# Ten late token tiles reach the last layer's first expert by products with slot tables, and the seams between stages are reordered

**Trace summary.** One profiled execution on the slowest core, in us unless ns is written; L12 is line 12 of the kernel. 1 busy time (PEld: TensorE's weight loads), 2 busy tenths in 40 slices (PEclk: granted clock), 3 DMA queues, 4 the chain that ended last, 5 costly groups with the idle time before them and its releaser, 6 DMA issues.

```text
span 880.2 us, 15545 instructions
## 1 busy us (share of the span) xinstructions
PE 841.5 (96%) x6008; PEld 658.2 (75%) x6008; DVE 462.7 (53%) x1240; ACT 326.6 (37%) x628; POOL 216.7 (25%) x246
## 2 busy tenths in 40 slices
PE   8999999999999997989999999988999999999996
PEld 7876576578888875667777777755778778988885
DVE  3875875300133217567777777766998886000000
ACT  3334111212231323456455545645454441112221
POOL 1212341021243310000001301113665126121212
PEclk9999999999999999999999999999999999999999
DMA  7134701052464456000000000000000012445441
GB/s 241 33 136 154 256 1 51 25 214 104 139 234 131 116 153 243 1 2 1 2 2 1 2 1 2 2 1 1 1 2 1 25 48 92 127 151 171 168 152 22
DMA packets 33972, 70.63 MB, mean 80 GB/s; under 512 B 9314, under 2 KB 24042, under 8 KB 29035
## 3 DMA queue, kind: packets, MB, share of 16 engines
q1 hardware_dynamic: 27033, 59.93, 19.1%
q0 software_dynamic: 6144, 8.31, 4.9%
q10 hardware_dynamic: 722, 1.39, 0.4%
HBM read 54.98 MB, written 14.80 MB: 79 GB/s over the span
## 4 chain that ended last, share of the span: by engine, by line
PE 87%; DVE 7%; ACT 2%; DVEq 2%; issue 2%; POOLq 0%; POOL 0%; ACTq 0%
PE banks L641 79%; DVE small L2048 2%; PE banks L1154 2%; PE banks L1233 2%; PE banks L981 1%; PE banks L788 1%; PE banks L1168 1%; PE banks L1047 1%; ACT arena L1516 1%; PE banks L1192 1%; DVE arena L1661 1%; ACT arena L1335 1%; PE banks L737 1%; DVE small L1646 0%; ACT arena L1531 0%
## 5 line engine op out<-in xcount | busy, mean ns | idle before, releaser
L1335 ACT ACTIVATE arena<-banks 128x512 f32<-128x512 f32 (+4 forms) x185 | 107.0, 597 | 171.4 <-PE banks L788 37.6
L641 PE MATMUL banks<-arena 32*120 32x256 f32 (+6 forms) x1808 | 156.0, 373 | 7.8 <-DVE small L2048 4.8
L641 PEld LDWEIGHTS banks<-arena 32*120 32x120 f32 (+5 forms) x1808 | 97.4, 161 | 36.3 <-issue 16.5
L641 PE MATMUL banks<-ffw,arena 128*128 128x256 f32 (+2 forms) x640 | 117.3, 338 | 0.0
L641 PE MATMUL banks<-arena,ew 128*128 128x256 f32 x512 | 115.8, 385 | 1.4 <-ACT arena L1335 1.4
L641 PE MATMUL banks<-ew,arena 128*128 128x256 f32 x512 | 113.2, 379 | 0.0
L641 PEld LDWEIGHTS banks<-arena,ew 128*128 128x128 f32 x512 | 99.0, 194 | 15.8 <-ACT arena L1335 2.0
L641 PEld LDWEIGHTS banks<-ew,arena 128*128 128x128 f32 x512 | 96.3, 190 | 12.4
L641 PEld LDWEIGHTS banks<-ffw,arena 128*128 128x128 f16 (+1 forms) x640 | 84.5, 135 | 23.8 <-issue 2.4
L2048 DVE TENSOR_REDUCE small<-banks 128x16 f32<-128x1920 f32 x32 | 69.0, 2158 | 23.3 <-PE banks L641 23.2
L1531 ACT ACTIVATE arena<-banks,mcol 120x2048 f32<-120x2048 f32 x32 | 63.1, 1973 | 16.0 <-PE banks L641 16.0
(11 more groups left out here) (246 smaller groups left out, 1294.9 us busy)
## 6 DMA issues: line engine op xcount, KB each, us to landing
ew<-in_w SPq DMA_DIRECT2D x32, 1024.0 KB, 7.2
xrow<-arena SPq DMA_DIRECT2D x1, 2064.0 KB, 22.2
arena<-xrow SPq DMA_DIRECT2D x8, 258.0 KB, 4.2
zrow<-arena SPq DMA_DIRECT2D x8, 256.0 KB, 2.2
ffw<-in_shared SPq DMA_DIRECT2D x2, 1024.0 KB, 6.9
acc<-x SPq DMA_DIRECT2D x4, 512.0 KB, 3.5
ffw<-in_tern SPq DMA_DIRECT2D x2, 1024.0 KB, 7.7
out<-x SPq DMA_DIRECT2D x8, 256.0 KB, 2.0
```

The source lines that it names most:

```text
L641: return pe.matmul(o, l, r, start=a, stop=b)
L1335: return nc.scalar.activation(o, i_, ACT.Copy)
```

**Starting point.**

| what | value |
|---|---|
| median of 3 runs | 880.34 us (879.66 to 882.14) |
| the profiled execution | 881.88 us, its span 880.2 us |
| TensorE (PE) busy | 841.5 us, 96% of the span |
| VectorE (DVE) busy | 462.7 us, 53% |
| ScalarE (ACT) busy | 326.6 us, 37% |
| GpSimd (POOL) busy | 216.7 us, 25% |
| mean granted TensorE clock | 0.99 |
| PE's share of the chain that ended last | 87% (DVE 7%, ACT 2%) |
| last layer's attention and gate | from about 674 us to 743 us |
| last layer's experts | from 759.4 us to the end |

**Reference program.**

```python
def reference(...):
    x = x + tanh(g_xattn[0]) * L0_xattn(layernorm(x), ctx)      # one head
    x = x + tanh(g_ffn[0])   * L0_ffn(layernorm(x))             # experts pick tokens, and a shared one
    x = x + tanh(g_xattn[1]) * L1_xattn(layernorm(x), ctx)      # 16 heads
    x = x + tanh(g_ffn[1])   * L1_ffn(layernorm(x))             # spectral product
    x = x + tanh(g_xattn[2]) * L2_xattn(layernorm(x), ctx)      # 16 heads
    x = x + tanh(g_ffn[2])   * L2_ffn(layernorm(x))             # ternary weights, gelu, layernorm
    x = x + tanh(g_xattn[3]) * L3_xattn(ctx, layernorm(x))      # one head
    x = x + tanh(g_ffn[3])   * L3_ffn(layernorm(x))             # below
    return x

def L3_ffn(x, wg, w1, w2):        # 2048 tokens of 256, 8 experts, C = 256 slots each
    gates = softmax(x2d @ wg); idx = argmax(gates)
    mask = one_hot(idx)
    loc = cumsum(mask, axis=0) - 1          # rank of a token within its expert
    mask = mask * (loc < C)
    ...
    dispatched = einsum('szfc,szm->zfcm', dispatch, xr)    # token rows into slots
    h = relu(einsum('ecm,emh->ech', di, w1))               # 256 -> 1024
    eo = einsum('ech,ehm->ecm', h, w2)                     # 1024 -> 256
    return einsum('szfc,zfcm->sm', combine, eo)
```

**Change tried.**

- Last layer: the first expert's rows are no longer read back after all tokens have landed. The rows of the first six tiles (the first group) are scattered and read back as before, as soon as these six have landed, and are transposed into two PSUM banks by accumulating products with the identity. For each of the ten later tiles a table of 128 tokens x 256 slots is made, which has 1 where a token's slot is that column; TensorE adds tile-transposed times table to the same two banks. ScalarE makes the tables of tiles 6 to 13 (abs of the difference, then relu of one minus it), VectorE those of 14 and 15.
- All ten later tiles are still scattered, for the seven other experts, whose rows are read when they have landed. The second expert's transposes are put inside the second product of the first expert.
- Ranks, slots and exponentials of the second and third group come earlier in the loop. Fill products of 14 and 15 before two gate turns, of 9 before the last ranks, and of 40 and 5 before the experts go; one of 10 is new.
- Layer 0: the transposes of the first expert's rows go between the turns of the weights and the folding products, and two waits are moved.
- The multi-head attention of layers 1 and 2: the first keys, values and queries, and the products of the ternary part's bias rows are reordered; the keys and values of step 1 use another PSUM bank. At its end one VectorE normalisation (with its in-order place) goes behind the first tiles of the ternary part, and the first statistics come before the last addition to x.

```diff
-FILL = {0: {0: 6}, 3: {5: 6, 6: 14, 7: 15}}
+FILL = {0: {0: 6}, 3: {5: 6}}
 GROUPS = [(0, 3), (3, 5), (5, 7), (7, 8)]
+EARLY = 2 * GROUPS[0][1]
...
+        late = c.take((NT - 2 - EARLY) * CAP, "p (i n) -> p i n", i=NT - 2 - EARLY)
+        assert c.at <= 14272
+        c.at = 18906
+        latest = c.take(2 * CAP, "p (i n) -> p i n", i=2)
+        slot256 = Mf[:, 0, :]
...
+        def kv(v):
+
+            return 5 if v == 1 else 6
...
-            sp.wait_ge(gt["moved"], 16 * NT)
+            sp.wait_ge(gt["moved"], 16 * EARLY)
             rows_of = xrow[0:T, :].rearrange("(e t p) n -> p e t n", p=P, t=TB)
-            for e in range(E):
-                sp.dma_start(G3[:, e, :, :], rows_of[:, e, :, :]).then_inc(ex["rows" if e else "rows0"], 16)
+            sp.dma_start(G3[:, 0, :, 0:D], rows_of[:, 0, :, 0:D]).then_inc(ex["rows0"], 16)
+            sp.wait_ge(ex["gather2"], 64 + 16 * (NT - EARLY))
+            sp.dma_start(G3[:, 1, :, :], rows_of[:, 1, :, :]).then_inc(ex["blank"], 16)
+            for e in range(2, E):
+                sp.dma_start(G3[:, e, :, :], rows_of[:, e, :, :]).then_inc(ex["rows"], 16)
+            sp.dma_start(G3[:, 0, :, D:], rows_of[:, 0, :, D:]).then_inc(ex["rows"], 16)
...
-                 .then_inc(gt["moved"], 16)
+                 .then_inc(gt["moved"] if t < EARLY else ex["gather2"], 16)
...
+                    g.wait_ge(ex["rows0"], 16)
                     for n, (a, b) in enumerate(GROUPS[1:]):
-                        g.wait_ge(gt["slot"], n + 2)
+                        g.wait_ge(gt["slot"], 5 if b == NB else n + 2)
...
+            s16 = slot256.rearrange("p (a b) -> p a b", a=16)
+            g.tensor_scalar(s16, bcast(iota16[:, :], 2, 16), 16.0, None, ALU.mult)
+            g.drain()
+            g.tensor_tensor(s16, s16, bcast(iota16[:, :], 1, 16), ALU.add)
...
-                    if n == 3:
-                        fill(psum[3], 9)
+                    if n == 1:
+                        fill(psum[3], 10)
...
+                def late_rows(*tiles):
+
+                    for t in tiles:
+                        pe.wait_ge(*((gt["slot"], 4) if t >= NT - 2 else (su["consts"], 2 + t - EARLY)))
+                        if t == EARLY:
+                            pe.wait_ge(one["V_sb"], b0 + NB)
+                        table = latest[:, t - NT + 2, :] if t >= NT - 2 else late[:, t - EARLY, :]
+                        for k in range(KC):
+                            m = mm(psum[k][:, 0:CAP], zx[:, t, k * P:(k + 1) * P], table, t == EARLY, t == NT - 1)
+                    return m
+
+                def early_rows():
+
+                    pe.wait_ge(ex["rows0"], 16)
+                    for k in range(KC):
+                        for t in range(TB):
+                            mm(psum[k][:, t * P:(t + 1) * P], G3[:, 0, t, k * P:(k + 1) * P], ident[:, :], False, False)
...
+                        if L == 3 and s == NB:
+                            group_ranks(1)
+                        elif s == NB + 1:
+                            late_rows(6, 7, 8)
+                            group_ranks(2)
                         if 2 <= s:
                             gate_turn(s - 2)
                         if 1 <= s <= NB:
                             values(s - 1)
-                        if L == 3 and s in (6, 8, 9):
-                            group_ranks((6, 8, 9).index(s))
+                        if L == 3 and s == 6:
+                            group_ranks(0)
+                        elif s == NB + 1:
+                            late_rows(9)
...
+                        early_rows()
+                        late_rows(10)
                         group_ranks(3)
-                        fill(psum[3], 40)
-                        pe.wait_ge(gt["moved"], 16 * NT)
-                        fill(psum[3], 5)
+                        late_rows(11, 12, 13, 14, 15).then_inc(ex["xT_ps"], 1)
...
+                column(psum[7][:, 256:256 + KC], WT[:, 1], COL["q3"])
                 product(psum[0], WT[:, 2], W["o3"]).then_inc(su["B_ps"], 1)
-                column(psum[1][:, 256:256 + KC], WT[:, 1], COL["q3"])
-                o = psum[1][:, 0:D]
+                o = psum[7][:, 0:D]
...
-            fold_turns()
-            fold_products()
...
-                    elif b == 0 and u == 0:
-                        pe.wait_ge(q["rows0"], 16)
+                    elif n == 1:
+                        pe.wait_ge(q["blank"], 32)
                     else:
                         pe.wait_ge(q["rows"], 16 * (E - 1))
+                    if L == 0 and n == 1:
+                        pe.wait_ge(su["col_sb"], 3)
...
+                def second(i, u, between=lambda: None):
...
+                            if t and k == 4:
+                                between()
...
-                prepare(BASE[L], 0, 0)
+                if L == 0:
+                    fold_turns()
+                    prepare(BASE[L], 0, 0)
+                    fold_products()
+                    pe.wait_ge(su["B_sb"], 3)
+                    pe.wait_ge(sh["x"], T // 512 * 2 + 1)
...
+                    if L == 3 and n == 0:
+                        second(b + BASE[L], u, lambda: prepare(BASE[3], 0, 1))
+                        continue
...
-            pe.wait_ge(su["B_sb"], 3)
-            pe.wait_ge(su["col_sb"], 3)
-            pe.wait_ge(sh["x"], T // 512 * 2 + 1)
...
-                        pe.wait_ge(q["q_sb"], v + 1)
+                        pe.wait_ge(q["q_sb"], v + (v > 1))
...
-                def tern_rows():
+                def tern_weights():
                     pe.wait_ge(su["tern"], 1)
                     pe.wait_ge(ex["y_sb"], E)
                     for m_ in range(MC):
                         mm(psum[4 + m_ // 4][:, (m_ % 4) * P:(m_ % 4 + 1) * P], lnwb[:, 0, m_:m_ + 1].to_broadcast([P, P]),
                            ident[:, :], True, True)
-                    for a in range(2):
-                        for m_ in range(MC):
-                            for l in range(2):
-                                m = mm(psum[7][:, a * D:(a + 1) * D], lnhl[:, l, a, m_:m_ + 1].to_broadcast([P, P]), wp[:, m_, :],
-                                       m_ == 0 and l == 0, m_ == MC - 1 and l == 1)
-                    m.then_inc(su["trow_ps"], 1)
+
+                def tern_row(a):
+                    for m_ in range(MC):
+                        for l in range(2):
+                            m = mm(psum[7][:, a * D:(a + 1) * D], lnhl[:, l, a, m_:m_ + 1].to_broadcast([P, P]), wp[:, m_, :],
+                                   m_ == 0 and l == 0, m_ == MC - 1 and l == 1)
+                    return m
...
                 keys(0)
+                tern_weights()
                 values(0)
-                tern_rows()
+                tern_row(0)
                 turn_z(0)
+                tern_row(1).then_inc(su["trow_ps"], 1)
                 pe.wait_ge(load["browT"], 16 * 4)
                 queries(0)
                 for s in range(UN + 2):
@@ -1265,15 +1319,17 @@
                         side_turn(s - 4)
                     elif new:
                         turn_z(s + 1)
+                    if s == 1:
+                        values(1)
                     if past:
                         attend(s - 2, 1)
-                    if free and new:
+                    if new and (free or s == 0):
                         keys(s + 1)
                     if s == UN + 1:
                         tern_hidden(0)
                     if old:
                         turned_scores(s - 1, 0)
-                    if new and not free:
+                    if 1 <= s < 4:
                         queries(s + 1)
                     if past:
                         turn_O(s - 2)
@@ -1287,7 +1343,7 @@
                         tern_hidden(1)
                     if now:
                         scores(s, 1)
-                    if spectrum:
+                    if spectrum or s == 0:
                         queries(s + 1)
                     elif new and not free:
                         keys(s + 1)
@@ -1299,9 +1355,11 @@
                         turn_back(s - 2)
                     if old:
                         turned_scores(s - 1, 1)
-                    if new:
+                    if past and not free:
+                        output(s - 2)
...
+                def slot_tables(*tiles):
+
+                    for t in tiles:
+                        nc.scalar.activation(late[:, t - EARLY, :], slot256, ACT.Abs, scale=-1.0, bias=slotf[:, t:t + 1])
+                    act.drain()
+                    for t in tiles:
+                        nc.scalar.activation(late[:, t - EARLY, :], late[:, t - EARLY, :], ACT.Relu, scale=-1.0,
+                                             bias=onesf[:, 0:1]).then_inc(su["consts"], 1)
...
+                        if L == 3 and s == NB:
+                            group_exp(1)
+                        elif s == NB + 1:
+                            act.wait_ge(gt["slot"], 2)
```

(124 more changed lines are left out.)

**Effect.** New time over old: 0.9774, so faster.

The changed kernel takes 861.06 us (median of 4 runs, 860.62 to 861.51) against 881.12 us before (4 runs beside it, 879.66 to 882.14): ratio 0.9774, 95% interval 0.9756 to 0.9791. It is faster by 20 us, more than the 12.5 us that were predicted.

A forecast was written before the change was run, and what follows sets the result against it. The prediction took TensorE to bound nearly the whole kernel, so only its waits, fills and slow stretches pay. It summed 6.5 + 2.5 + 1.5 + 1 + 1 = 12.5 us, from 880.3 to 868 us, range 863 to 873.

The forecast's parts named there:

- last gate: Seam before the last layer's experts: products by slot tables replace scatter, landing, load, transposes and eviction for the first expert; 6.5 us saved.
- start of the multi-head attention: Idle gaps of 1.63 and 1.57 us where TensorE waits for ScalarE's keys; 2.5 us of the pair counted as saved.
- ternary seam: Idle gap of 1.80 us where TensorE waits for VectorE's low parts; 1.5 us of it counted as saved.
- fold seam: Before layer 0's experts: hiding transposes and eviction, with 1.27 us idle there, gives 1 us; 1 us more counted for clock.
- slots about as late as before: Last gate: fills ahead of the last ranks go, but find-slots work moves ahead of the last gate's normalisation; slots ready at 749.70.
- 1.74, 0.69 and 1 us: Last gate, after the slots: last two tiles' products, waiting for the eviction, VectorE's two tables; first expert near 753.
- counted at 1 us of 3: Before layer 0's experts TensorE runs at half clock; if the clock stays up another 3 us, of which 1 us counted.
- The way to the other side: ScalarE's tables and early ranks delay the last gate turn 5 us, new 4 to 5 us gaps lower the clock: 884 us; slower 0.02.

**Why the prediction had the direction right and the size wrong.**

Forecast was 868 us with a range of 863 to 873; measured was 861.06 us. The main cause of the gain is that TensorE waits less, or bridges less waiting with fills, at four seams. Compared at the same clock in the traces, the last gate gives 7.8 us, the start of the multi-head attention 5.5 us, the fold of weights ahead of layer 0's experts 2.1 us and the ternary seam 1.5 us, 16.9 us together. With one of them undone in the changed kernel, the times corrected to full clock rise by 7.7 us (last gate), 5.1 us (attention start) and 1.9 us (fold seam); over the whole change they fall from 874.6 to 858.5 us, by 16.1 us. The other 4 to 5 us are clock: the mean granted clock was 0.9917 over 23 executions of the kernel before and 0.9970 over four of the changed one, which is 3.9 us at 0.73 us for each 0.001 and 4.7 us if all time at half clock counts as lost.

- **The last gate, forecast 6.5 us, measured 7.8 to 7.9 us.** The mechanism held: products with slot tables put the first expert ahead of the scatters. With this part put back, the kernel took 869.31 us and the old chain of last scatter, landing, reload and transposes was back. What failed was the step "slots about as late as before", which set the new start from the slots of one trace at 749.70 us. Those slots were late themselves: TensorE was at half clock from about 743.7 to 747.1 us, its nine fills ahead of the last ranks ended late, and the ranks started 6.89 us behind the first of the ten late scatters, against 5.53 us in an execution where the same fills ran at full clock and 5.61 us in one without them. The old path did not feel this, since GpSimd's ten scatters ran without a break from 740.69 to 752.14 us, whatever the slots did. The new path starts from the slots, and in the changed kernel they came 1.8 us sooner (29.45 us behind the last values products instead of 31.22 us): 1.3 us is this delay that fell away, and about 0.5 us is the rest, in which VectorE had the third group's slots ready (730.40 us) before it took up the last logits (731.07 us), where before it took the last logits up only when these slots were done (744.72 us). From the slots to the expert the saving was 6.2 us. The forecast's own terms (1.74, 0.69 and 1 us) gave 6.3 us there, which it took as 6.5; TensorE's products for five tiles ended 2.3 us behind the last tables, where the forecast had two tiles left to do.
- **The start of the multi-head attention, forecast 2.5 us, measured 5.5 us, plus 1.5 us of clock in the one trace of the kernel before.** This is the largest miss among the waits. The sum took the two waits that it had read, 1.63 and 1.57 us for ScalarE's evictions of keys. The same order caused others of 0.78, 0.69, 0.77 and 0.77 us, which the change took away too: in two later steps the values products waited for the key eviction that frees their PSUM bank, where the output products now stand in between, and the queries products waited for the eviction of z, since nothing stood between them and its transposes. With this part undone these six waits were there again with 6.2 us, 1.1 us of other waits that the change had brought were gone, and the distance over the attention was 5.52 us longer, 2.89 us of it from the loop and 2.63 us from the order ahead of it.
- **The ternary seam, forecast 1.5 us, measured 1.5 us.** The wait of 1.80 us for VectorE's low parts went and one of 0.28 us for VectorE came. This part was not undone by itself; its distance is the same to 0.03 us in three profiles with the old order and in five with the new.
- **The seam ahead of layer 0's experts, where two weight matrices are folded, forecast 1 us and 1 us of clock, measured 5.0 us in the traces.** Order alone gave 2.1 us: an execution of the old order without a half-clock stretch took 131.28 us over this distance, the changed kernel 129.22 us. The forecast counted 1 of the 1.27 us of gaps, and not that the wait for the turned weights (0.85 us) would be halved (0.41 us) by the transposes put into it; some 0.4 us stay unexplained. The other 2.9 us, to 134.22 us, are the half-clock stretch in the one trace that the forecast read.
- **The clock, counted at 1 us of 3, measured 4 to 5 us over the kernel.** The prediction discounted the half-clock stretch it had read and took none for the others: the trace of the kernel before has them also at 350 to 355 and 743 to 747 us. The traces show why the gain can't be booked to one place. With the fold seam put back the changed kernel took 862.45 to 863.58 us four times and 865.66 us once, the last with the clock at 0.50 again from 196 to 200 us. The kernel before with that seam's two gaps filled had no stretch there and another at 716 to 727 us; with the gaps open it had none there either in one of two profiles. Kernels with fewer gaps had the higher mean clocks (0.9948 to 0.9970 with the change or most of it, 0.9917 before), but filling two gaps alone moved it only to 0.9934, which is within the scatter of executions. Which gap sets a stretch off in a given execution stays open. The Trainium skill, "TensorE: Matmul & The Clock Gate", section "What's actually happening", says that the number of matmuls at the low clock when a kernel starts differs between runs of the same kernel. The executions here differ likewise in mean clock (0.985 to 0.997 for one unchanged kernel), through stretches in the middle of the kernel.
- **The way to the other side did not happen.** ScalarE's tables and the early ranks were to put off the last gate turn by 5 us. The transposes of that turn start 23.4 us behind the last values products against 23.0 us before.

**What to carry to other kernels.**

Where an order of work on TensorE meets one eviction that is late, add up all waits for that eviction's engine over the first steps of the pipeline, not only the longest rows: here the small ones nearly doubled the waits that went, from 3.2 to 6.2 us. Before taking an event as the start of a chain, look whether the next engine's queue was already busy at that moment; a queue without a break (ten scatters at 1.26 us) makes it worth nothing that its later entries are ready sooner. And before taking a position from a trace as a starting point for new work, look at the granted clock just ahead of it: here half clock had held the last slots by 1.3 us, which the old path hid and the new one did not have. Book the clock as its own term, from the mean granted clock of many executions of each kernel, since one profile shows only where it fell this time.

**What the runs showed of the hardware.**

- One kernel with the same instructions took 877.17 to 888.36 us in 23 executions; the mean granted clock of each (0.997 to 0.985) goes with the time, 0.73 us for each 0.001 by a straight line through them.
- In two profiles a stretch of about 7 us at half clock (about 194 to 201 us) came with gaps of 0.58 and 0.69 us that had four transposes between them; the clock had fallen before the second gap. In a third profile with the same two gaps it stayed at 1.00. In all three the DMA loads ran at about 400 GB/s.
- Fill products are not free when the clock falls: nine of them took 3.76 us with most of them at half clock and 2.25 us at full clock, which put the ranks behind them 1.3 us later. 54 of them took 15.15 us where 45 had taken 10.29 us, and the expert behind them started 8.2 us behind the reload instead of 4.6 us.
- Ten indirect scatters in a row from GpSimd, of 128 rows each, started one each 1.26 us (0.96 us busy, 0.30 us between) whether TensorE was at half or full clock: 11.44 to 11.45 us from the first to the last start in four executions.
